# Causal attention with key blocks ordered by query half: one bank of weighted sums and a ring of four banks

## The edit

The twelve blocks of a group are taken first for the queries 0 to 511 (four key blocks, all diagonal), then for the queries 512 to 1023 (eight key blocks, the last four diagonal). One PSUM bank, 4, holds the sums of first one half, then the other; the ring has four banks, 0 to 3. ScalarE copies the first half's sums to `OTB` after the exponentials of the fifth block, once the fourth product is done, and the first product of the second half waits for that copy. The first O step stands before E step 28 of 48; the second stays at the end. A ring step four after an O step waits for VectorE's output. `OTB` no longer lies in the space of `PT` but has its own 4 KB per partition, and a DMA scratch size is set to 4096. Attention A uses the same list of blocks, so its order changes too.

```diff
-E_CHUNKS = [(kt, c) for kt in range(NT) for c in range(kt // 4, 2)]
+E_CHUNKS = [(kt, c) for c in range(2) for kt in range(4 * c + 4)]
+FIRST_HALF = sum(c == 0 for _, c in E_CHUNKS)
+RING, M_RING, PV_BANK = 4, 5, 4
...
     for i in range(n_e):
+        if i == G * (FIRST_HALF + 3):
+            steps.append(("O", 0))
         steps.append(("E", i))
...
-    steps += [("O", 0), ("O", 1)]
+    steps += [("O", 1)]
...
+        OTB = sb("OTB", [P, 1024])
-        OTB = BIG[:, 8192:9216]
...
-            return PS[:, u % (5 if kind == "M" else 3), :]
+            return PS[:, u % (M_RING if kind == "M" else RING), :]
...
-                    back = 5 if T_STEPS[g][u][0] == "M" else 3
+                    back = M_RING if T_STEPS[g][u][0] == "M" else RING
...
-                    if kind in ("M", "X"):
+                    if kind == "O":
+                        pe.wait_ge(ao_ready, 2 * i + 2)
+                    elif kind in ("M", "X"):
...
+                    if n == FIRST_HALF:
+                        pe.wait_ge(ot_ready, 1)
                     for s in range(G):
-                        last = mm(PS[32 * s:32 * s + 32, 3 + c, q0 - 512 * c:512], VB[:, g % 2, kt, s, :],
+                        last = mm(PS[32 * s:32 * s + 32, PV_BANK, q0 - 512 * c:512], VB[:, g % 2, kt, s, :],
...
-                    if kind == "O" and i == 0:
+                    if kind == "O" and i == 1:
                         values(NCH - 1)
...
+                        if n == FIRST_HALF and s == G - 1:
+                            act.wait_ge(pv_done, FIRST_HALF)
+                            ac.activation(OTB[:, 0:512], PS[:, PV_BANK, :], ACT.Copy).then_inc(ot_ready, 1)
-                    elif kind == "O" and i == 0:
+                    elif kind == "O" and i == 1:
                         yield t + 0.1
                         act.wait_ge(pv_done, NCH)
-                        for c in range(2):
-                            ac.activation(OTB[:, 512 * c:512 * c + 512], PS[:, 3 + c, :],
-                                          ACT.Copy).then_inc(ot_ready, 1)
+                        ac.activation(OTB[:, 512:1024], PS[:, PV_BANK, :], ACT.Copy).then_inc(ot_ready, 1)
...
-    nc = bacc.Bacc("TRN2", target_bir_lowering=False, num_devices=1)
+    nc = bacc.Bacc("TRN2", target_bir_lowering=False, num_devices=1, dynamic_dma_scratch_size=4096)
```

## The program it belongs to

```python
x = x + attn_a(layernorm(x))        # one set of scores for 16 heads
x = x + ffn(layernorm(x))           # fp4_linear(silu(fp4_linear(x, w_gate)) * fp4_linear(x, w_up), w_down)
x = x + attn_b(layernorm(x))        # the part that the change touches
x = x + ffn(layernorm(x))

# attn_b, for each of 16 heads:
scores = einsum('bhqd,bhkd->bhqk', q, k) * scale       # 16 content + 32 rotary dimensions
scores = where(causal, scores, -inf)
out = einsum('bhqk,bhkd->bhqd', softmax(scores), v)
```

## Baseline

| what | value |
|---|---|
| time, median of 3 runs | 4657.64 us |
| span of the profiled execution | 4658.7 us |
| PE busy | 3565.0 us (77%) |
| DVE (VectorE) busy | 2906.1 us (62%) |
| ACT (ScalarE) busy | 1547.8 us (33%) |
| POOL (GpSimd) busy | 1382.0 us (30%) |
| chain that ended last | PE 33%, DVE 27%, issue 17%, POOL 12%, ACT 5%, DMA 4% |

### Its profile

One profiled execution on the slowest core, in us unless ns is written; L12 is line 12 of the kernel. 1 busy time (PEld: TensorE's weight loads), 2 busy tenths in 40 slices (PEclk: granted clock), 3 DMA queues, 4 the chain that ended last, 5 costly groups with the idle time before them and its releaser, 6 DMA issues.

```text
span 4658.7 us, 57579 instructions
## 1 busy us (share of the span) xinstructions
PE 3565.0 (77%) x20618; PEld 1884.0 (40%) x20618; DVE 2906.1 (62%) x7506; ACT 1547.8 (33%) x3130; POOL 1382.0 (30%) x1580
## 2 busy tenths in 40 slices
PE   3668877788777887788776887778877788778876
PEld 2333434344434444344343443434444344434323
DVE  5635584865838566585656757486583865749437
ACT  1213333333323333233332333333333333323341
POOL 1321132332414223241323413233141422324214
PEclk8779988899888998899988998889998899989887
DMA  1012101121020210202102111112101121020200
GB/s 57 1 34 74 29 19 35 32 62 34 3 58 10 62 35 3 67 1 62 35 3 67 40 31 28 35 32 62 35 3 35 32 62 34 3 66 1 71 19 10
DMA packets 96911, 160.62 MB, mean 34 GB/s; under 512 B 13905, under 2 KB 33233, under 8 KB 95569
## 3 DMA queue, kind: packets, MB, share of 16 engines
q1 hardware_dynamic: 96592, 156.60, 13.0%
HBM read 81.05 MB, written 58.72 MB: 30 GB/s over the span
## 4 chain that ended last, share of the span: by engine, by line
PE 33%; DVE 27%; issue 17%; POOL 12%; ACT 5%; DMA 4%; SPq 1%; POOLq 0%; DVEq 0%; another core or an unknown queue 0%; ACTq 0%
DVE NM L1327 5%; POOL HQ L683 5%; PE PS L1032 5%; POOL SC L678 3%; PE PS L926 3%; DMA BIG<-content_parts_d 3%; PE PS L807 2%; PE PS L741 2%; PE PS L776 2%; DVE SC L1273 2%; DVE ST L1239 2%; PE PS L777 2%; PE PS L1037 2%; PE PS L759 2%; PE PS L1011 2%
## 5 line engine op out<-in xcount | busy, mean ns | idle before, releaser
L1086 ACT ACTIVATE BIG<-PS 128x512 f32<-128x512 f32 (+3 forms) x1536 | 701.2, 489 | 928.2 <-PE PS L777 925.3
L1327 DVE TENSOR_REDUCE NM<-PS 128x1 f32<-128x512 f32 (+3 forms) x1536 | 803.8, 549 | 126.1 <-PE PS L762 108.0
L759 PE MATMUL PS<-BIG 128*128 128x512 f16 (+3 forms) x1536 | 498.0, 355 | 302.9 <-DVE NM L1327 210.9
L776 PE MATMUL PS<-BIG 128*128 128x512 f16 (+3 forms) x1536 | 514.7, 342 | 132.0 <-ACT BIG L1086 50.3
L926 PE MATMUL PS<-WGU_hi,SC 128*128 128x352 f16 x2048 | 500.2, 339 | 79.8 <-DVE SC L1447 67.4
L678 POOL TENSOR_TENSOR SC<-SC 128x352 f16<-128x352 f32 x256 | 238.9, 933 | 926.2 <-DVE SC L1282 926.2
L777 PE MATMUL PS<-QX,KX 128*128 128x512 f16 (+3 forms) x1536 | 508.6, 338 | 0.0
L630 POOL TENSOR_SCALAR_AFFINE_SELECT BIG<-BIG 128x512 f32<-128x512 f32 x256 | 165.0, 645 | 894.0 <-ACT BIG L1086 892.9
L654 POOL TENSOR_TENSOR SC<-SC 128x512 f32<-128x512 f32 x128 | 162.1, 1266 | 815.1 <-DVE SC L1485 815.1
L683 POOL TENSOR_TENSOR HQ<-SC,BMH 128x352 f16<-128x352 f16 x512 | 391.4, 786 | 20.1
L759 PEld LDWEIGHTS PS<-BIG 128*128 128x128 f16 x1536 | 152.7, 101 | 583.7 <-DVE NM L1327 411.0
(11 more groups left out here) (188 smaller groups left out, 6214.6 us busy)
## 6 DMA issues: line engine op xcount, KB each, us to landing
BIG<-rope_parts_d SPq DMA_DIRECT2D x192, 256.0 KB, 3.8
rope_parts_d<-SC SPq DMA_DIRECT2D x128, 256.0 KB, 2.4
BIG<-content_parts_d SPq DMA_DIRECT2D x128, 128.0 KB, 5.4
XU<-n_L_attn_a_hidden_states SPq DMA_DIRECT2D x8, 1024.0 KB, 5.6
content_parts_d<-SC SPq DMA_DIRECT2D x64, 128.0 KB, 2.5
XV<-XU SPq DMA_DIRECT2D x8, 1024.0 KB, 4.8
out_y<-XV SPq DMA_DIRECT2D x8, 1024.0 KB, 4.5
content_parts_d<-CLQ SPq DMA_DIRECT2D x32, 128.0 KB, 2.6
```

The lines of the kernel that those rows point to most:

```text
L759: last = mm(o[:, 0:w], q[:, s, qt * P:(qt + 1) * P], kk[:, s, k0:k1], start=True, stop=not diagonal)
L776: mm(o[:, 0:q1 - q0], kk[:, s, kt * P:(kt + 1) * P], q[:, s, q0:q1], start=True, stop=False)
L1086: ac.activation(PT[:, n % 2, s, 0:q1 - q0], ring(u, kind)[:, 0:q1 - q0], ACT.Exp, scale=SCALE_B).then_inc(e_done, 1)
L1327: ve.tensor_reduce(out, o[:, 0:k1 - k0], AX.X, ALU.max, negate=True).then_inc(m_done, 1)
```

## Measured

Change in run time: +1.4%.

The changed kernel takes 4728.48 us (median of 4 runs, 4725.23 to 4733.07) against 4659.95 us of the kernel before beside it: a ratio of 1.0144 (95% interval 1.0129 to 1.0158), 68.5 us slower.

The account below looks back on a forecast made before the run. No single engine was taken to set the end; the chain of waits was 33% TensorE, 27% VectorE, 17% issue, 12% GpSimd. 4658 - 55 - 24 + 15 = 4594, stated as 4600 us, range 4530 to 4680.

Parts of the forecast that it names:

- The fourth bank: TensorE's ring before the maxima's score matmuls: one more step of slack, at most 165 us, a third taken: 55 us gain.
- Half of the output work off each group's end: At 24 group ends, one copy and half of the transposes and output steps move midway, about 1 us each: 24 us.
- The midway work: Mid-group: ScalarE's copy, about 0.6 us, plus a wait for the fourth product, 32 times, mostly hidden: 15 us cost.
- the slower outcome that the prediction named: Midway output steps delay VectorE, then TensorE's ring, holding up feed-forward 3 us in 32 groups: 4730 us; slower 0.18.
- The diagonal blocks in a row: Four diagonal blocks follow each other, so GpSimd's masks bunch up; the last four already do so; no time charged.

## Looking back

### Why the prediction was wrong

The forecast was 4600 us, faster, with a range of 4530 to 4680 us; the kernel took 4728 us, 1.4% slower. **The main cause is the first half's output step in the middle of each group.** With that step alone moved back to the end, and the new order, the single bank and the ring of four kept, the kernel took 0.9976 of the time before instead of 1.0144. The attention of a batch runs in four groups of heads, and all engines meet between them. Over seven batches the third groups lost 40 us, most of it through TensorE's clock, and the fourth groups 37 us, most of it through a VectorE that came late and the clock after it.

- *The fourth bank, taken as 55 us of gain.* The mechanism was right and the size was not. TensorE's waits for VectorE before the maxima fell from 210.9 to 130.9 us, but with a ring of three in the changed kernel, which brought these waits back to 210.0 us, the time went from a ratio of 1.0144 only to 1.0164 (intervals overlap; the profiled spans differ by 24 us). A wait taken from TensorE shortens a group only where that wait sets its end. In the last batch, whose groups have little other work beside the attention, two groups became 5.8 and 5.4 us shorter; 2.4 and 1.6 us of it go back with a ring of three, and the block order alone had brought 3.1 and 2.4 us.
- *Half of the output work off each group's end, taken as 24 us of gain.* This is the step that failed: it ended its sum at the group's end. The end of the second group did become shorter, by 1.3 us (from its last product of weighted sums to the next group's first transfer 3.16 us instead of 4.46), about as forecast, and it stayed so with both output steps at the end, so the copy midway did it and not the step. But what TensorE has left there is four transposes between idle stretches, and it takes part of the third group's start at the lower clock: in the batch looked at a granted 0.67 over the first 12 us instead of 1.00, and sixteen small matmuls in 3.14 us instead of 1.99. The third group grew from 115.2 to 120.9 us, mean of seven batches. With eight useless matmuls, about 2.1 us, at that end the clock was 1.00 again, the group 116.0 us and the ratio 1.0052. The prediction had no term for the clock. With both output steps at the end the third group was 116.8 us, so the step midway makes most of this loss and the rest of the change a part.
- *The midway work, taken as 15 us of cost, mostly hidden.* This term failed too. The copy by ScalarE was costed, and VectorE's output step only in the slower outcome that the prediction named beside its forecast. In the fourth group VectorE stands 20.31 us behind TensorE's transposes of that step. Most of that it would have stood anyway (18.59 us before, for ScalarE); what counts is that the normalisation of the latents, work for the next sequence that is queued behind it, starts 2.24 us after its data, and that TensorE idles through it and comes out at the lower clock, a product in 1.92 us. The group grew from 131.7 to 137.0 us. With only VectorE's step moved behind that normalisation it took 133.4 us and the kernel 1.0032 of the time before. With VectorE as late as ever, but the engines' orders merged so that an attention step and a product lie between the two groups of the latents' transposes, it took 133.6 us. So for most of the loss both are needed, the late normalisation and the gap at TensorE. The Trainium skill, "PSUM — Partial Sum Buffer", section on engine and sequencer instructions, calls VectorE's queue strict FIFO; the normalisation that waited with its data ready agrees.
- *The diagonal blocks in a row, taken as harmless.* The block order alone in the kernel before measured 1.0015 (1.0000 to 1.0030), about as harmless as said: 1.3 us more in the fourth group, two of seven third groups at a low clock (0.58, 119.9 us), and a shorter last batch.
- *The slower outcome that the prediction named: output steps that hold up VectorE and TensorE's ring, 3 us in each of 32 groups, 4730 us.* Its total is within 2 us of the measured time by luck, though its culprit is the right one. Its way is right only for VectorE in the fourth group: the loss is 5 to 6 us in two groups of each of seven batches, the third group's half of it through the clock, and the list of waits has none of TensorE's ring for VectorE's output step.

Left open: with both output steps at the end the third group still varied, 114.8 to 122.4 us, along with the granted clock at its start, and with the block order alone it did so with the same TensorE instructions in the 5 us ahead; what decides it there was not tried. Nor was the 1 us that the second group lost.

### What to carry to other kernels

Before work is taken off the end of a stage, ask what the engine does in its place: a TensorE left with little to do where all engines meet can start the next stage partly at half clock. Here the stage's end became 1.3 us shorter and the next stage 5.8 us longer. When a step is moved ahead in one engine's fixed order, look at what is queued behind it and when its data come, not at how long the step itself takes. A list of waits can overstate what a deeper ring brings: here 79 us of waits went away for 9 us of time by the ratios and 24 us by the two profiled spans.

### What the runs showed of the hardware that was not expected

- The same sixteen matmuls (128x64, f32) took 1.99 us at a granted clock of 1.00 and 3.14 us where it was 0.67 over the 12 us from their start. About 2.1 us of matmuls that computed nothing, the last of them ending 0.55 us ahead of the sixteen, made the difference.
- Within one execution of one program, with both output steps at the end, the third group's first 12 us were granted between 0.56 and 0.86, and the group was 122.4 us at the lowest and 114.8 us at the highest.
- With the block order alone in the kernel before, TensorE ran the same instructions in the 5 us ahead of each third group, and the first 12 us of the group were granted 1.00 in five batches and 0.58 in two.
